# Triangular tile sums, sums and totals in a group's own turn, relu into PSUM, and the last group's rows read by SP

## The chip, the cores and the metric

One core of one Trainium2 chip runs the whole kernel. The metric is the device time of one execution in microseconds. TensorE is called PE, VectorE DVE, ScalarE ACT, GpSimd POOL and SyncE SP, as in the profile.

## The reference

100000 nodes with 48 features, 25000 edges (`src`, `dst`, sorted by `dst`), all float32. Two layers of a graph network, each with a residual:

```python
h = jnp.maximum(_layernorm(x), 0.0)
msgs = edge_weight[:, None] * (h @ w)[src]
x = x + relu(segment_sum(msgs, dst, num_segments=100000) + b)      # layer 1

h = jnp.maximum(_layernorm(x), 0.0)
tmp = jnp.concatenate([h[dst], h[src], edge_attr], axis=1)         # 48 + 48 + 32
x = x + segment_sum(relu(tmp @ W1 + b1) @ W2 + b2, dst)            # layer 2
```

## The kernel before

Only rows of nodes that an edge names are normed and multiplied. The edges lie in 196 tiles of 128, four tiles to a group (`GT`), 49 groups (`NG`). Several edges of a group can have the same `dst`. A group's `same` matrix (512 x 512, by four row tiles) says which edges share a node; multiplied with it, the messages of one node are summed, and the first edge of the node within the group gets the row number (`row`), the others a spare row. POOL then adds the sums to a table in DRAM with an accumulating indirect DMA, 128 rows in each.

**Start.** SP loads the indices, clears spare rows and loads weights. ACT issues 28 stores that fill `agg` with the bias (L407, 0.67 MB each) and computes only after that. SP waits until they have landed, then loads `ea` (L184) and the first four chunks of x (L187).

**Layer 1.** POOL gathers x rows of `src` for 13 groups ahead (`AHEAD1`, L222), waits for the filled `agg`, and then runs 49 turns (L259 to L262): four scatters of group g into `agg` (`add`, L251) and three or four gathers of later groups. `begun` (L242) spreads the gathers so that they end `LAG` = 5 turns before the last. `add` waits until the scatters of the group before have landed (L249), since the same node can be in both. For a group, DVE centres the rows (L322, L323), compares (`compare`, L318: four times 128 x 512), counts earlier edges and finishes `wh`; ACT squares, takes roots and copies results out of PSUM; PE multiplies `wh` with `same` (`node_sums`, L478), and ACT's copy of that with w (`product`, L486). The sum of group g is copied by ACT in turn g + 1, its total (`total1`) in turn g + 2.

**Middle.** When all scatters have landed, POOL gathers 196 tiles of `agg` by `src` (L230). Meanwhile the whole node table is updated in 28 chunks of 128 x 1344 in four buffers (`DENSE`): SP loads x and `agg`, DVE computes max(agg, 0) + x in one instruction on two SBUF operands (`node_chunk`, L358), SP stores the chunk to `mid` and to `out_rows` (L201, L202). DVE takes the chunks between its turns for the gathered groups; chunk 27 belongs to turn 47. POOL may hold gathers of up to `RING` = 8 groups that DVE has not centred.

**Layer 2.** POOL waits until all of `mid` is stored, gathers rows of `dst` from it (L238) for 5 groups (`AHEAD2`), waits for the stores of `out_rows`, and runs 49 turns as in layer 1, scattering into `out_rows`. PE transposes the concatenated rows, multiplies with W1, sums with `same` and multiplies with W2. Group g's `sums` and `product` come in turn g + 1, its `total2` on DVE in turn g + 2.

Every engine runs its instructions in program order, and each waits on semaphores written out by hand. SP waits at L195 for all scatters of layer 1, at L210 for those of layer 2.

## Time and profile before

| | us |
|---|---|
| median of the runs before | 1547.35 (1545.73 to 1547.4) |
| profiled execution, device time | 1544.36 |
| its span | 1542.6 |
| POOL busy | 1204.1 (78% of the span) |
| PE busy | 855.4 (55%) |
| DVE busy | 640.0 (41%) |
| ACT busy | 281.1 (18%) |
| first scatter of layer 1 starts | 71.07 |
| first gather of the middle starts | 634.74 |
| first gather of layer 2 starts | 903.60 |
| first scatter of layer 2 starts | 932.44 |

All durations come from one profiled execution. The issue of an indirect DMA counts as busy time of POOL; the issue of a plain DMA is not counted as busy on SP or ACT, its rows are marked SPq and ACTq. Between two instructions of POOL lie 0.30 us that the profile calls issue.

### The profile page before, as it was taken

How to read it: one execution, taken by the hardware profiler on the slowest of the kernel's cores; microseconds unless marked ns; L12 is line 12 of the kernel's file. 1: busy time of each engine (PE TensorE's matmuls, PEld its weight loads, DVE VectorE, ACT ScalarE, POOL GpSimd, SP SyncE). 2: the span in 40 equal slices, each digit the busy share in tenths (PEclk: the TensorE clock that was granted, in tenths of full speed). 3: DMA queues.
4: the chain of work that ended last, by engine and by line, in shares of the span. 5: the costliest groups of instructions: out<-in, count | busy, mean ns of one | idle time of the engine just before them, and what ended most of it. 6: DMA issues, size and time to landing. Idle time of an engine off the chain costs nothing.

```text
span 1542.6 us, 9591 instructions
## 1 busy us (share of the span) xinstructions
PE 855.4 (55%) x2450; PEld 389.9 (25%) x2450; DVE 640.0 (41%) x1967; ACT 281.1 (18%) x884; POOL 1204.1 (78%) x984
## 2 busy tenths in 40 slices
PE   0799554564554654000000029979788887978880
PEld 0233111111111211000000015444444444444440
DVE  2798334343343432154444555333333333333330
ACT  0444122122122211011111112111111111111110
POOL 6778888888888886777777777888888888888875
PEclk9999776776777777555555559887777777777785
DMA  8932222222222222478889831222222222222221
GB/s 349 288 87 16 15 16 16 16 15 16 15 16 15 16 16 12 137 254 307 307 305 345 297 117 15 16 16 17 16 16 16 16 16 16 17 16 16 17 14 9
DMA packets 98342, 125.06 MB, mean 81 GB/s; under 512 B 68699, under 2 KB 78751, under 8 KB 98288
## 3 DMA queue, kind: packets, MB, share of 16 engines
q0 software_dynamic: 75264, 24.15, 18.8%
q1 hardware_dynamic: 18848, 81.01, 14.6%
q10 hardware_dynamic: 4176, 19.29, 3.1%
q8 instruction: 20, 0.33, 0.1%
q14 instruction: 34, 0.28, 0.1%
HBM read 56.75 MB, written 67.63 MB: 81 GB/s over the span
## 4 chain that ended last, share of the span: by engine, by line
POOL 57%; DMA 17%; issue 16%; DVE 4%; ACTq 2%; PE 2%; ACT 1%; POOLq 0%; DVEq 0%
POOL out_rows L251 15%; POOL agg L251 14%; POOL summed_src L230 13%; DMA out_rows<-tot,row 9%; POOL cat L238 8%; DMA agg<-tot,row 8%; POOL cat L222 6%; ACTq L407 2%; DVE same L318 2%; PE ps_sum L478 1%; DVE scratch L337 1%; DMA summed_src<-agg,idx 0%; DVE wh L350 0%; ACT std L416 0%; POOLq L155 0%
## 5 line engine op out<-in xcount | busy, mean ns | idle before, releaser
L478 PE MATMUL ps_sum<-same,wh 128*49 128x512 f32 x392 | 248.5, 793 | 251.2 <-DVE wh L350 251.0
L251 POOL DMA_INDIRECT out_rows<-tot,row x196 | 310.0, 1582 | 71.7 <-issue 58.2
L251 POOL DMA_INDIRECT agg<-tot,row x196 | 307.2, 1568 | 70.1 <-issue 57.9
L322 DVE TENSOR_REDUCE total<-cat 128x4 f32<-128x192 f32 x147 | 51.7, 352 | 596.8 <-DMA cat<-mid,idx 334.8
L318 DVE TENSOR_SCALAR same<-ps_dst,dst_col 128x512 f32<-128x512 f32 x392 | 266.5, 742 | 13.1 <-PE ps_dst L472 13.0
L510 PE MATMUL ps_catT<-ident,cat 128*128 128x128 f32 x196 | 41.6, 349 | 391.4 <-DVE cat L364 391.4
L230 POOL DMA_INDIRECT summed_src<-agg,idx x196 | 206.3, 1053 | 61.2 <-issue 59.5
L222 POOL DMA_INDIRECT cat<-in_x,idx x196 | 190.3, 971 | 64.9 <-issue 48.2
L238 POOL DMA_INDIRECT cat<-mid,idx x196 | 190.0, 970 | 62.5 <-issue 47.2
L478 PE MATMUL ps_sum<-same,hid 128*128 128x512 f32 x392 | 224.1, 724 | 0.7 <-ACT hid L461 0.7
L412 ACT ACTIVATE sq<-xc 128x192 f32<-128x192 f32 x147 | 53.2, 362 | 694.3 <-DVE xc L323 694.1
L478 PEld LDWEIGHTS ps_sum<-same,wh 128*49 128x49 f32 x392 | 59.3, 164 | 437.4 <-DVE wh L350 252.3
L510 PEld LDWEIGHTS ps_catT<-ident,cat 128*128 128x128 f32 x196 | 26.6, 172 | 429.9 <-issue 318.1
L486 PEld LDWEIGHTS ps_out<-w_sb,sumT 49*128 49x128 f32 (+1 forms) x784 | 113.7, 221 | 42.3 <-issue 39.9
L486 PE MATMUL ps_out<-w_sb,sumT 49*128 49x49 f32 (+1 forms) x784 | 119.4, 301 | 0.7 <-ACT sumT L422 0.7
L472 PE MATMUL ps_dst<-dst_line,ident 49*128 49x512 f32 x196 | 109.7, 641 | 6.0 <-DVE dst_line L310 6.0
L478 PEld LDWEIGHTS ps_sum<-same,hid 128*128 128x128 f32 x392 | 88.2, 237 | 98.0 <-issue 97.0
L370 DVE SCALAR_TENSOR_TENSOR cat<-summed_src,cat 128x192 f32<-128x192 f32 x49 | 17.7, 361 | 178.7 <-DMA summed_src<-agg,idx 178.7
L436 ACT ACTIVATE scalar_scratch<-same 128x128 bf16<-128x128 f32 x147 | 59.5, 405 | 113.8 <-DVE same L318 113.8
L517 PEld LDWEIGHTS ps_hid<-w_sb,catT 128*128 128x128 f32 x392 | 65.2, 252 | 52.8 <-issue 31.6
L517 PE MATMUL ps_hid<-w_sb,catT 128*128 128x128 f32 x392 | 76.9, 357 | 0.0
L514 PE MATMUL ps_hid<-b_sb,ones 1*128 1x512 f32 x98 | 74.8, 852 | 0.0
(47 smaller groups left out, 636.9 us busy)
## 6 DMA issues: line engine op xcount, KB each, us to landing
agg<-node_x ACTq DMA_DIRECT2D x28, 672.0 KB
node_x<-in_x SPq DMA_DIRECT2D x28, 672.0 KB, 8.0
node_agg<-agg SPq DMA_DIRECT2D x28, 672.0 KB, 6.9
mid<-node_x SPq DMA_DIRECT2D x28, 672.0 KB, 3.1
out_rows<-node_x SPq DMA_DIRECT2D x28, 672.0 KB, 5.6
cat<-in_x,idx POOLq DMA_INDIRECT x196, 2.5
cat<-in_ea SPq DMA_DIRECT2D x1, 3136.0 KB, 18.6
agg<-tot,row POOLq DMA_INDIRECT x196, 3.1
```

The lines of the kernel that those rows point to most:

```text
L222: pool.indirect_dma_start(cat[:, t, D:2 * D], None, x, bass.IndirectOffsetOnAxis(ap=idx[:, g, t % GT:t % GT + 1], axis=0))\
L230: pool.indirect_dma_start(summed_src[:, g % RING, t % GT, :], None, agg, bass.IndirectOffsetOnAxis(ap=idx[:, g, t % GT:t % GT + 1], axis=0))\
L238: pool.indirect_dma_start(cat[:, t, 0:D], None, mid, bass.IndirectOffsetOnAxis(ap=idx[:, g, c:c + 1], axis=0))\
L251: pool.indirect_dma_start(to, bass.IndirectOffsetOnAxis(ap=row[:, g * GT + t:g * GT + t + 1], axis=0), tot[:, slot, t * D:(t + 1) * D], No ...
L318: last = nc.vector.tensor_scalar(same[:, k % 2, t, :], ps_dst[k % 2][:, :], dst_col[:, g, t:t + 1], None, ALU.is_equal)
L436: nc.scalar.activation(scalar_scratch[:, t * (t - 1) // 2 * P:t * (t + 1) // 2 * P], same[:, g % 2, t, 0:t * P], ACT.Copy, accum_out=n_til ...
L472: nc.tensor.matmul(ps_dst[k % 2][:, :], ident[0:NG, g:g + 1].broadcast_to([NG, P]), dst_line[:, :], start=True, stop=True).then_inc(spread, 1)
L478: last = nc.tensor.matmul(ps_sum[g % 2][0:height, :], left[:, t, :], same[:, k % 2, t, :], start=t == 0, stop=t == GT - 1)
L486: last = nc.tensor.matmul(ps_out[g % 2][:, tile(t, width)], sumT[0:height, g % 2, tile(t)], right, start=True, stop=True)
L510: last = nc.tensor.transpose(ps_catT[:, tile(t)], cat[:, g * GT + t, :], ident[:, :])
L514: nc.tensor.matmul(ps_hid[:, :], ones[:, :], b1_sb[:, :, :].rearrange("a t n -> a (t n)"), start=True, stop=False)
L517: last = nc.tensor.matmul(ps_hid[:, tile(t)], catT[:, tile(t)], w1_sb[:, :], start=False, stop=t == GT - 1)
```

## The change

- `same` is computed and used as a triangle: row tile t is compared with columns 0 to 128 (t + 1) only, and `node_sums` runs from the widest tile to the narrowest. A node's first edge still gets the contributions of its own and all later tiles.
- Sums, product and total of a group come in the group's own turn in both layers (`total2` in the next turn of DVE, after `normal`).
- The relu of a node chunk is made by ACT, from SBUF into three PSUM tiles (`relu_chunk`), and DVE adds x in three pieces from PSUM. A chunk is stored to `mid` only; `out_rows` is copied from `mid`, DRAM to DRAM, 14 chunks later (`COPY_LAG`), the last 14 after the last chunk.
- The last group's rows (`BY_SP` = 1) are no longer gathered by POOL in layer 1 (x by `src`) and layer 2 (`mid` by `dst`). SP reads, for each of 128 partitions, four indices into registers and issues four DMAs of one row of 192 bytes (`read_rows`). In layer 1 this stands after the first loads of x, in layer 2 after the copies. The 196 gathers of the middle stay on POOL.
- `AHEAD1` 13 to 12, `AHEAD2` 5 to 7, `LAG` 5 to 3.
- The 28 fills of `agg` are issued by SP, and the weight loads by ACT.

```diff
-AHEAD1, AHEAD2 = 13, 5
-LAG = 5
+AHEAD1, AHEAD2 = 12, 7
+LAG = 3
+COPY_LAG = 14
+PIECES = 3
+BY_SP = 1
...
+        def read_rows(sp, g, first, dst_of, table, last, done):
+            for p in range(P):
+                _, rows = nc.values_load_multi_w_load_instructions(
+                    idx[p:p + 1, g, first:first + GT], engines=[mybir.EngineType.SP], min_val=0, max_val=last,
+                    skip_runtime_bounds_check_because="ids name nodes of the table")
+                for t in range(GT):
+                    sp.dma_start(dst_of(g)[p:p + 1, t, :], table[bass.ds(rows[t], 1), :]).then_inc(done, 16)
...
             for c in range(DENSE):
                 load_x(c)
+            for g in range(NG - BY_SP, NG):
+                read_rows(sp, g, 0, from_src, x, N - 1, src_rows_read)
             sp.wait_ge(one.added, 16 * NT)
...
+            def copy_out(c):
+                mid_landed(c)
+                sp.dma_start(out_v[:, bass.ts(c, CHUNK * D)], mid_v[:, bass.ts(c, CHUNK * D)]).then_inc(out_stored, 16)
...
-                sp.dma_start(out_v[:, bass.ts(c, CHUNK * D)], node_x[:, s, :]).then_inc(out_stored[s], 16)
...
+                if c >= COPY_LAG:
+                    copy_out(c - COPY_LAG)
+            for c in range(NC - COPY_LAG, NC):
+                copy_out(c)
+            for g in range(NG - BY_SP, NG):
+                read_rows(sp, g, GT, from_dst, mid, NPAD - 1, dst_rows_read)
...
             def begun(g, ahead):
-                return min(NT, GT * ahead + -(-g * (NT - GT * ahead) // (NG - LAG)))
+                n = GT * (NG - BY_SP)
+                return min(n, GT * ahead + -(-g * (n - GT * ahead) // (NG - BY_SP - LAG)))
...
-                    last = nc.vector.tensor_scalar(same[:, k % 2, t, :], ps_dst[k % 2][:, :], dst_col[:, g, t:t + 1], None, ALU.is_equal)
+                    n = (t + 1) * P
+                    last = nc.vector.tensor_scalar(same[:, k % 2, t, 0:n], ps_dst[k % 2][:, 0:n], dst_col[:, g, t:t + 1], None, ALU.is_equal)
...
-                nc.vector.scalar_tensor_tensor(out=node_x[:, s, :], in0=node_agg[:, s, :], scalar=0.0, in1=node_x[:, s, :],
-                                               op0=ALU.max, op1=ALU.add).then_inc(mid_ready, 1)
+                for k in range(PIECES):
+                    part = node_x[:, s, bass.ts(k, piece)]
+                    dve.wait_ge(relu_ready, PIECES * c + k + 1)
+                    last = nc.vector.tensor_tensor(part, ps_relu[c % 2][k][:, 0:piece], part, ALU.add)
+                last.then_inc(mid_ready, 1)
...
+            def relu_chunk(c):
+                s, n = c % DENSE, c // DENSE
+                act.wait_ge(agg_loaded[s], 16 * (n + 1))
+                wait(act, mid_ready, c - 1)
+                for k in range(PIECES):
+                    nc.scalar.activation(ps_relu[c % 2][k][:, 0:piece], node_agg[:, s, bass.ts(k, piece)], ACT.Relu)\
+                        .then_inc(relu_ready, 1)
...
-                for t in range(GT):
-                    last = nc.tensor.matmul(ps_sum[g % 2][0:height, :], left[:, t, :], same[:, k % 2, t, :],
-                                            start=t == 0, stop=t == GT - 1)
+                for t in reversed(range(GT)):
+                    n = (t + 1) * P
+                    last = nc.tensor.matmul(ps_sum[g % 2][0:height, 0:n], left[:, t, :], same[:, k % 2, t, 0:n],
+                                            start=t == GT - 1, stop=t == 0)
```

## Rows read from the trace of the kernel before

**Rows 1.** The page: the chain that ended last, by engine.
```profile
POOL 57%; DMA 17%; issue 16%; DVE 4%; ACTq 2%; PE 2%; ACT 1%; POOLq 0%; DVEq 0%
```

**Rows 2.** Groups by line: busy us, mean ns of one, idle before and releaser.
```profile
L251 POOL DMA_INDIRECT out_rows<-tot,row x196 | 310.0, 1582 | 71.7 <-issue 58.2 <-DMA out_rows<-tot,row 9.3 <-DVE tot L387 4.2
...
L230 POOL DMA_INDIRECT summed_src<-agg,idx x196 | 206.3, 1053 | 61.2 <-issue 59.5 <-DMA agg<-tot,row 1.7
...
L238 POOL DMA_INDIRECT cat<-mid,idx x196 | 190.0, 970 | 62.5 <-issue 47.2 <-DMA out_rows<-tot,row 12.2 <-DMA mid<-node_x 3.0
...
L358 DVE SCALAR_TENSOR_TENSOR node_x<-node_agg,node_x 128x1344 f32<-128x1344 f32 x28 | 43.4, 1552 | 0.0
```

**Rows 3.** Timeline of POOL, start of layer 1: start us, us, instruction, idle before.
```profile
66.08 0.94 POOL L222 DMA_INDIRECT cat<-in_x,idx  x1 [1.44 <-DVE xc L323]
...
71.07 1.62 POOL L251 DMA_INDIRECT agg<-tot,row  x1 [0.30 <-issue]
...
86.22 1.61 POOL L251 DMA_INDIRECT agg<-tot,row  x1 [2.87 <-DMA agg<-tot,row]
```

**Rows 4.** Timeline of POOL: first scatters of three successive groups of layer 1.
```profile
541.77 1.61 POOL L251 DMA_INDIRECT agg<-tot,row  x1 [0.30 <-issue]
...
554.36 1.61 POOL L251 DMA_INDIRECT agg<-tot,row  x1 [0.30 <-issue]
...
565.72 1.61 POOL L251 DMA_INDIRECT agg<-tot,row  x1 [0.30 <-issue]
```

**Rows 5.** Timeline of POOL: group 45's first scatter, first gather of the middle.
```profile
597.83 1.54 POOL L251 DMA_INDIRECT agg<-tot,row  x1 [2.23 <-DMA agg<-tot,row]
...
634.74 1.02 POOL L230 DMA_INDIRECT summed_src<-agg,idx  x1 [1.74 <-DMA agg<-tot,row]
```

**Rows 6.** Timeline of DVE in the middle: one node chunk.
```profile
647.18 1.55 DVE L358 SCALAR_TENSOR_TENSOR node_x<-node_agg,node_x 128x1344 f32<-128x1344 f32 x1
```

**Rows 7.** Timeline of POOL: a gather of the middle, first gather of layer 2.
```profile
647.34 2.21 POOL L230 DMA_INDIRECT summed_src<-agg,idx  x1 [0.30 <-issue]
...
903.60 0.94 POOL L238 DMA_INDIRECT cat<-mid,idx  x1 [3.04 <-DMA mid<-node_x]
```

**Rows 8.** Timeline of POOL, layer 2: first scatter; scatters near the end.
```profile
932.44 1.70 POOL L251 DMA_INDIRECT out_rows<-tot,row  x1 [4.17 <-DVE tot L387]
...
1495.49 1.56 POOL L251 DMA_INDIRECT out_rows<-tot,row  x1 [0.30 <-issue]
1499.35 1.54 POOL L251 DMA_INDIRECT out_rows<-tot,row  x1 [2.30 <-DMA out_rows<-tot,row]
```

**Rows 9.** Timeline of SP's DMA issues: start us, us in all, instruction.
```profile
6.50 4.56 SPq L182 DMA_DIRECT2D b_sb<-in_b  x4
...
60.15 17.69 SPq L187 DMA_DIRECT2D node_x<-in_x  x4
...
649.12 0.43 SPq L202 DMA_DIRECT2D out_rows<-node_x  x1
```

**Rows 10.** Timeline of ACT's DMA issues, start of the kernel.
```profile
5.47 35.45 ACTq L407 DMA_DIRECT2D agg<-node_x  x28
```

**Rows 11.** Timeline of DVE, group 48 of layer 2, rows landed to last total.
```profile
1491.57 0.35 DVE L322 TENSOR_REDUCE total<-cat 128x4 f32<-128x192 f32 x1 [8.57 <-DMA cat<-mid,idx]
...
1492.24 2.72 DVE L318 TENSOR_SCALAR same<-ps_dst,dst_col 128x512 f32<-128x512 f32 x4
...
1495.52 0.36 DVE L387 TENSOR_TENSOR tot<-ps_out,bias 128x192 f32<-128x192 f32 x1
...
1505.47 0.36 DVE L387 TENSOR_TENSOR tot<-ps_out,bias 128x192 f32<-128x192 f32 x1 [4.72 <-issue]
```

**Rows 12.** Timeline of PE, layer 2: the eight passes of one group's node sums.
```profile
1312.16 5.87 PE L478 MATMUL ps_sum<-same,hid 128*128 128x512 f32 x8
```

**Rows 13.** DMA queues, 700 to 800 us: packets, MB, share of 16 engines; gathers.
```profile
q1 hardware_dynamic: 6021, 28.80, 78.5%
q0 software_dynamic: 2332, 1.79, 7.7%
...
summed_src<-agg,idx POOLq DMA_INDIRECT x73, 6.0
```

More of the change, by code:

```diff
@@ L164, in from_src, with chunks @@
             return cat[:, tiles(g), D:2 * D]
+        def chunks(g):
+            return range(g * NC // (NG - 1), min(NC, (g + 1) * NC // (NG - 1)))
+        def read_rows(sp, g, first, dst_of, table, last, done):
[5 more added lines that the diff above has]
+                    sp.dma_start(dst_of(g)[p:p + 1, t, :], table[bass.ds(rows[t], 1), :]).then_inc(done, 16)
         block = ctx.enter_context(nc.Block())
@@ L175, in _ @@
             sp.dma_start(agg_spare, zero).then_inc(spare_stored, 16)
[L176 to L183 removed]
+            sp.wait_ge(bias_filled, 1)
+            for c in range(NC):
+                sp.dma_start(agg_v[:, bass.ts(c, CHUNK * D)], bias_rows.rearrange("p r d -> p (r d)")).then_inc(agg_begun, 16)
             sp.dma_start(cat[:, :, 2 * D:], ea).then_inc(ea_loaded, 16)
@@ L271, in _ @@
                 gather_dst(t)
-            for s in range(DENSE):
-                pool.wait_ge(out_stored[s], 16 * len(range(s, NC, DENSE)))
+            pool.wait_ge(out_stored, 16 * NC)
             for g in range(NG):
@@ L330, in _ @@
             for g in range(NG):
-                dve.wait_ge(one.gathered[g % RING], 16 * GT * (g // RING + 1))
+                if g < NG - BY_SP:
+                    dve.wait_ge(one.gathered[g % RING], 16 * GT * (g // RING + 1))
+                else:
+                    dve.wait_ge(src_rows_read, 16 * P * GT * (g - NG + BY_SP + 1))
                 centre(one, g, from_src(g))
@@ L372, in _ @@
                     centre(src2, g, from_src(g))
-                for c in range(g * NC // (NG - 1), min(NC, (g + 1) * NC // (NG - 1))):
+                for c in chunks(g):
                     node_chunk(c)
@@ L390, in _ @@
             for g in range(NG):
-                dve.wait_ge(two.gathered[g % RING], 16 * GT * (g // RING + 1))
+                if g < NG - BY_SP:
+                    dve.wait_ge(two.gathered[g % RING], 16 * GT * (g // RING + 1))
+                else:
+                    dve.wait_ge(dst_rows_read, 16 * P * GT * (g - NG + BY_SP + 1))
                 centre(two, g, from_dst(g))
@@ L438, in _ @@
                 root(one, g)
-                if g >= 1:
-                    sums(one, g - 1, D + 1)
-                if g >= 2:
-                    total1(g - 2)
-            total1(NG - 2)
-            sums(one, NG - 1, D + 1)
-            total1(NG - 1)
+                sums(one, g, D + 1)
+                total1(g)
+            def relu_chunk(c):
[5 more added lines that the diff above has]
+                        .then_inc(relu_ready, 1)
             for g in range(NG + 1):
@@ L449, in _ @@
                     square(src2, g)
+                    for c in chunks(g):
+                        relu_chunk(c)
                 if g >= 1:
@@ L457, in _ @@
                 nc.scalar.activation(catT[:, :], ps_catT[:, :], ACT.Copy).then_inc(catT_ready, 1)
-                if g >= 1:
-                    sums(two, g - 1, HID)
                 act.wait_ge(hidden, g + 1)
                 nc.scalar.activation(hid[:, :, :].rearrange("p t d -> p (t d)"), ps_hid[:, :], ACT.Relu).then_inc(hid_ready, 1)
-            sums(two, NG - 1, HID)
+                sums(two, g, HID)
         @block.tensor
@@ L497, in _ @@
                 node_sums(one, g, g, wh[:, g % 2, :, :], D + 1)
-                if g >= 1:
-                    product(one, g - 1, w_sb[:, :], D + 1, D + 1)
                 spread_dst(g + 2)
-            product(one, NG - 1, w_sb[:, :], D + 1, D + 1)
+                product(one, g, w_sb[:, :], D + 1, D + 1)
             pe.wait_ge(consts_loaded, 16 * (3 + GT))
@@ L518, in _ @@
                 last.then_inc(hidden, 1)
-                if g >= 1:
-                    product(two, g - 1, w2_sb[:, :], HID, D)
                 pe.wait_ge(hid_ready, g + 1)
@@ L524, in _ @@
                     spread_dst(NG + g + 2)
-            product(two, NG - 1, w2_sb[:, :], HID, D)
+                product(two, g, w2_sb[:, :], HID, D)
 def kernel(x, src, dst, edge_attr_32, edge_weight, L0_gnn_w, L0_gnn_b, L1_gnn_W1, L1_gnn_b1, L1_gnn_W2, L1_gnn_b2):
```

45 lines of the change are left out of this document (20 added, 25 removed).

## The prediction

> **What bounds the kernel now.** I read the chain of work that ended last first: POOL, its own issue gaps and the DMA landings it waits for hold 90% of the chain, DVE, PE and ACT 7% [rows 1]. So the kernel is GpSimd's instruction stream, and every other engine matters only where GpSimd waits for it. The groups by line then give what GpSimd does [rows 2]: 196 scatters into each output table, 1.58 us each, and three times 196 gathers, 0.970 us each in L238 (0.94 in an undisturbed row [rows 7]). The reader should notice that the middle gathers, L230, are dearer: 1.053 us. With the 0.30 us gap before each instruction a gather costs 1.25 us. A turn of four scatters and four gathers is 554.36 - 541.77 = 12.59 us, with three gathers 565.72 - 554.36 = 11.36 us [rows 4]: four scatters cost 7.6 us, and no landing is waited for as long as three gathers lie between two groups of scatters. In the last turns no gather is left, and the wait for the landing shows: 634.74 - 597.83 = 36.9 us for four turns and the step to the next gather [rows 5]; layer 2 has the same, a 2.30 us wait before 1499.35 [rows 8]. With the last step 8.8 us (no 0.6 us of restart), a turn without gathers costs 9.4 us, 1.8 us more than its scatters.
>
> **The change part by part.**
>
> *Rows read by SP.* GpSimd loses four gathers in layer 1 and four in layer 2: 8 x 1.25 = 10.0 us. SP gets, twice, 128 register loads and 512 one-row DMAs. SP is otherwise idle there, so it costs nothing while it is in time. Layer 1: SP gets behind its four x loads at 60.15 + 17.69 = 78 us [rows 9]; group 48's sum is needed when its scatter comes, by my sum at 617 us, and a group takes 14 us from landed rows to its sum (1491.57 to 1505.83, in layer 2) [rows 11]. That leaves (603 - 78) / 512 = 1.02 us per row. Layer 2: SP starts some 30 us after the first gather of this layer and has until 599 us after it, 1.11 us per row. No row shows a DMA whose address is in a register, nor a register load. The nearest for the issue: 0.43 us for a 128-partition store (L202), and 4.56 / 4 = 1.14 us for the one-partition loads of L182 [rows 9]. The latter lie wholly inside ACT's burst of 28 issues (5.47 to 40.9 us), themselves 1.27 us each [rows 10]; I read L182 as waiting its turn behind that burst, and nobody else issues hardware DMAs where SP will read rows. I take 0.43 us and allow as much again for registers and addresses, 0.6 to 0.9 us: 310 to 460 us in all, hidden. Bounds 0.43 and 1.3 us. The Trainium skill (DMA: Bandwidth & Descriptors, "Latency and other measured facts") puts a floor of about 600 ns under a `tensor_load`; an estimate from that page is 0.15 us per row for a load of four, which would make 0.58 us, and no run here shows it.
>
> *Fewer groups ahead, LAG 3.* The gathers end one turn later, so one turn fewer per layer waits for a landing: 1.8 us each, 3.6 us. A group must now be summed within two turns of its last gather, 18.8 us, against the 14 us above.
>
> *Short turns.* Sums, product and total of a group now come in its own turn. They lie on PE, ACT and DVE. Square, variance, root, reciprocal and normal of the next group now start only when ACT has done this group's `sums`: five short instructions like the 0.35 us one at 1491.57, some 2 us with the handovers [rows 11]. Triangular sums take 5 of 8 column tiles: compare 2.72 to 1.7 us [rows 11], node sums 5.87 to 3.7 us at the slower of the paces that PE shows [rows 12]. That pays for the added waits; GpSimd's turn of 12 us still covers a PE turn of 9 to 12 us. Cost taken: 1 us at the two tails (0 to 6), nothing elsewhere.
>
> *Start of layer 1.* The 28 fills of `agg` go from ACT's queue to SP's, so ACT no longer stands until 41 us. They move the same bytes and land as they did, just before SP turns to the x loads at 60.15 [rows 9], before GpSimd is through 48 gathers. GpSimd's wait for DVE before 66.08 (1.44 us, 0.30 of it the usual gap) goes, 1.1 us [rows 3]: DVE is behind only because ACT stands. With four gathers fewer the first scatter moves from 71.07 to 65 us. Its landings then fall wholly under the loads of ea and x (before: 2.87 us idle at 86.22 [rows 3]); I keep that wait as it is, at worst 2.4 us more. Only 1.1 us of this is not counted yet.
>
> *The middle.* L358 takes two SBUF inputs and 1.55 us, 28 times. The gather that runs beside it takes 2.21 us instead of 0.94 [rows 6, 7]. All L230 together stand 206.3 - 196 x 0.944 = 21.3 us over the undisturbed price; 28 chunks at up to 2.21 - 0.94 = 1.27 us can carry nearly all of it. The new add reads PSUM and SBUF. That form exists: L387 at 1495.52 lies inside the scatter at 1495.49, which takes 1.56 us, the plain price [rows 8, 11]. So the excess goes: -20 us, if GpSimd still sets the pace. The node chunks are tied to the turns of gathers, so they speed up with it. Is there DMA time for that? Between 700 and 800 us the hardware queue moves 28.80 MB in 78.5 us of engine time, 367 GB/s; one 0.69 MB transfer is 1.9 us, a chunk of four 7.5 us, its seven gathers 0.7 us (7.7 us for 73 of them) [rows 13]: 8.2 us in a chunk's 8.6 us. It fits, barely; the first 14 chunks leave out their copy and have 1.9 us more room. At the end GpSimd waits for chunk 27's store, now 3.04 us [rows 7]: group 47's landing no longer hides behind stalled gathers (+1.3), and relu then add in pieces takes 1.4 us longer. Net -17 us (bounds -20 and -9).
>
> *Copies of mid to out.* Fourteen remain after the last store: 9.6 MB, 26 us at the rate above, begun 3 us before the first gather. GpSimd has 28 gathers, 35 us, to do first. Covered by 9 us if a DRAM-to-DRAM copy costs what a store costs, which no row shows.
>
> *Start of layer 2.* Now: 903.60 to 932.44, 28.8 us, of it 25 for 20 gathers and 3.9 waiting for the first total [rows 7, 8]. After: 35 us for 28 gathers, no wait; the eight were moved, four counted already. Gain 3.9 us.
>
> **Sum.** Gathers 10.0, turns 3.6, start 1.1, middle 17, first total 3.9, less 1 for tails: 34.6 us, say 35. The profiled execution took 1544.36 us, so 1509.4; the median of the runs is 3 us higher, 1547.35: 1512.4 us. Own range of this case: middle 9 to 20, tails 0 to 6, start -1.3 to 1.1, copies 0 to 8 us late: 1505 to 1530.
>
> **The rivals.**
>
> *Rows come late (slower).* If a row costs SP more than 1.02 us, group 48 of layer 1 isn't there, and its scatter, `one.added`, and all behind it wait. Price at L182's 1.14 us plus 0.1 for registers, 1.25 us: 640 us, 640 - 525 = 115 us in layer 1, and 640 - 569 = 71 in layer 2; 1512 + 186 = about 1698. For it: the only rows of one-partition loads, and that register work is unseen. Against: ACT's burst beside them. A milder case, 1.1 us, costs 38 and ends at 1550. Chance 0.17.
>
> *DRAM-to-DRAM copies cost double (a read and a write of the same memory).* Then the last 14 take 52 us, and the first scatter of layer 2 waits 52 - 3 + 2 - 35 = 16 us; in the second half of the middle a chunk wants 10.1 us of 8.6, up to 21 us, of which the loads issued three chunks ahead absorb about half: +26, 1538 us. The Trainium skill (DMA: Bandwidth & Descriptors, "Latency and other measured facts") speaks for it: HBM-to-HBM copies reach 207 to 214 GB/s there; by that figure the 14 take 45 us, an estimate, and the wait would be 9 us. No row here shows such a copy. Chance 0.15.
>
> *The PSUM form holds GpSimd too, or the middle becomes the transfers' or DVE's:* GpSimd leaves the middle when it did, the 17 us are lost: 1529 us. L387 speaks against it; DMA share near its limit for it. Chance 0.10.
>
> *The tails turn into waits for totals:* with PE at its slower pace a group takes 17 to 19 us from landing to total against 18.8: 5 us in layer 2 and 2 in layer 1, 1518 us. Chance 0.10. The forecast itself has 0.48.
>
> **How the numbers follow.** Forecast, tails, middle and copies hold 0.83 and all end faster; late rows hold 0.17, nearly all slower. 0.2% of this kernel, 3 us, is about what a measurement can tell from no change. Faster 0.81, same 0.02, slower 0.17. The range runs from 1503 to 1540: it holds all cases but the late rows.
>
> **What would show it.** Right: L230 at a mean near 0.95 us; the first scatters near 65 us and 35 us after the first L238 gather; three turns of 9.4 us at each layer's end; SP's rows ended before 540 and 1400 us. Wrong: a long idle on DVE before group 48's centring, released by SP's DMAs (late rows); idle of GpSimd before layer 2's first scatter, released by the copies; more than 8 us before the first L238 gather; POOL waiting for DVE or ACT totals in the last three turns.

## The result, and the profile after

The changed kernel takes 1510.89 us (median of four runs, 1506.81 to 1511.31) against 1547.0 us: ratio 0.976, 95% interval 0.974 to 0.978. Forecast were 1512.4 us and a range of 1503 to 1540. Its profiled execution took 1511.16 us, its span is 1509.0 us; before they were 1544.36 and 1542.6. I explain the 33.6 us between the spans.

The kernel after; line numbers are those of the changed kernel (L251 became L278, L222 L248, L230 L256, L238 L264, L358 L391). First the chain by engine, then GpSimd's groups by line:

```profile
POOL 60%; DMA 19%; issue 17%; DVE 1%; PE 1%; SPq 1%; POOLq 0%; ACT 0%; DVEq 0%
```
```profile
L278 POOL DMA_INDIRECT out_rows<-tot,row x196 | 307.8, 1571 | 68.9 <-issue 58.5 <-DMA out_rows<-tot,row 4.6 <-DVE tot L420 4.6
...
L256 POOL DMA_INDIRECT summed_src<-agg,idx x196 | 187.1, 955 | 61.3 <-issue 59.1 <-DMA agg<-tot,row 1.8 <-DVE xc L351 0.3
L264 POOL DMA_INDIRECT cat<-mid,idx x192 | 186.6, 972 | 66.4 <-issue 47.0 <-DMA out_rows<-tot,row 11.3 <-DMA mid<-node_x 8.2
```

The kernel is still GpSimd's instruction stream, now with 96% of the chain instead of 90% [rows 1]. The answer to the 1053 ns of the middle gathers [rows 2] is 955 ns. L264 has 192 gathers instead of 196.

The gather and DVE's adds of one node chunk, the answer to the 2.21 us of [rows 6, 7] (timelines of DVE and GpSimd):

```profile
869.05 0.62 DVE L391 TENSOR_TENSOR node_x<-ps_sum,node_x 128x448 f32<-128x448 f32 x1 [0.94 <-ACT ps_sum L485]
869.59 0.61 DVE L391 TENSOR_TENSOR node_x<-ps_out,node_x 128x448 f32<-128x448 f32 x1
```
```profile
868.79 0.94 POOL L256 DMA_INDIRECT summed_src<-agg,idx  x1 [0.30 <-issue]
870.03 0.94 POOL L256 DMA_INDIRECT summed_src<-agg,idx  x1 [0.30 <-issue]
```

By the timelines, 51 of the 196 gathers before overlap L358 and take 1.35 us on average, 2.33 at most; the other 145 take 0.947. In the changed kernel 56 overlap L391 and take 0.941 us on average, 0.95 at most.

Where GpSimd passes from stage to stage (its timeline: start, duration, idle before). The first two lines answer [rows 3], the third [rows 5], the fourth [rows 7], the rest [rows 8]:

```profile
65.61 1.62 POOL L278 DMA_INDIRECT agg<-tot,row  x1 [0.30 <-issue]
...
78.21 1.61 POOL L278 DMA_INDIRECT agg<-tot,row  x1 [0.30 <-issue]
...
625.73 1.02 POOL L256 DMA_INDIRECT summed_src<-agg,idx  x1 [1.83 <-DMA agg<-tot,row]
...
880.48 0.94 POOL L264 DMA_INDIRECT cat<-mid,idx  x1 [8.19 <-DMA mid<-node_x]
...
916.34 1.61 POOL L278 DMA_INDIRECT out_rows<-tot,row  x1 [1.14 <-DMA out_rows<-mid]
...
1464.33 1.61 POOL L278 DMA_INDIRECT out_rows<-tot,row  x1 [0.30 <-issue]
...
1473.82 1.54 POOL L278 DMA_INDIRECT out_rows<-tot,row  x1 [2.28 <-DMA out_rows<-tot,row]
...
1483.27 1.54 POOL L278 DMA_INDIRECT out_rows<-tot,row  x1 [2.34 <-DMA out_rows<-tot,row]
...
1494.94 1.54 POOL L278 DMA_INDIRECT out_rows<-tot,row  x1 [4.56 <-DVE tot L420]
```

The forecast column splits the prediction's terms by stage.

| stage, from one row of GpSimd to the next | before | after | difference | forecast |
|---|---|---|---|---|
| start to first scatter of layer 1 | 71.07 | 65.61 | -5.5 | -6.1 |
| from there to first gather of the middle | 563.7 | 560.1 | -3.6 | -1.8 |
| middle, to first gather of layer 2 | 268.9 | 254.8 | -14.1 | -17 |
| to first scatter of layer 2 | 28.8 | 35.9 | +7.0 | +6.2 |
| to the end of the span | 610.2 | 592.7 | -17.5 | -15.9 |

In layer 2, 45 turns with 164 gathers follow the first scatter (916.34 to 1464.33: 548.0 us), and three turns without gathers end the layer instead of four.

SP's rows in the changed kernel, first its timeline at the start, then the register loads (min/median/max in ns):

```profile
77.47 51.83 SPq L185 DMA_DIRECT2D cat<-in_x  x92
```
```profile
L181 SPq TENSOR_LOAD <-idx x256: 471/561/759, 76.8 to 1182.5; - x128
...
L185 SPq DMA_DIRECT2D cat<-in_x x512: 217/218/299, 77.5 to 366.9; - x171
```

92 rows in 51.83 us are 0.56 us a row. The 512 rows of layer 1 end at 367 us, of layer 2 at 1185 us, 200 us and more before they are wanted.

### The profile page after: what moved, and what is told of

The parts are those of the page before. It is cut to its first block, busy times and chain, and to the rows that moved or that the text cites. A ratio compares the mean times of both kernels' runs of the same rounds, so it can differ in the third digit from the quotient of the medians.

```text
span 1509.0 us, 13049 instructions
## 1 busy us (share of the span) xinstructions
PE 874.4 (58%) x2450; PEld 465.5 (31%) x2450; DVE 573.2 (38%) x2023; ACT 321.8 (21%) x968; POOL 1176.8 (78%) x976
## 4 chain that ended last, share of the span: by engine, by line
POOL 60%; DMA 19%; issue 17%; DVE 1%; PE 1%; SPq 1%; POOLq 0%; ACT 0%; DVEq 0%
POOL out_rows L278 16%; POOL agg L278 15%; POOL summed_src L256 12%; POOL cat L248 9%; DMA out_rows<-tot,row 8%; POOL cat L264 8%; DMA agg<-tot,row 8%; DMA out_rows<-mid 2%; PE ps_sum L520 1%; SPq L222 1%; DMA cat<-in_x,idx 1%; DMA summed_src<-agg,idx 0%; DVE same L346 0%; PE ps_dst L513 0%; DMA idx<-in_ids 0%
## 5 line engine op out<-in xcount | busy, mean ns | idle before, releaser
L520 PE MATMUL ps_sum<-same,wh 128*49 128x512 f32 (+3 forms) x392 | 217.7, 733 | 260.5 <-DVE wh L381 260.5
L278 POOL DMA_INDIRECT out_rows<-tot,row x196 | 307.8, 1571 | 68.9 <-issue 58.5
L278 POOL DMA_INDIRECT agg<-tot,row x196 | 307.7, 1570 | 65.8 <-issue 57.0
L264 POOL DMA_INDIRECT cat<-mid,idx x192 | 186.6, 972 | 66.4 <-issue 47.0
L248 POOL DMA_INDIRECT cat<-in_x,idx x192 | 187.3, 975 | 62.7 <-issue 47.0
L256 POOL DMA_INDIRECT summed_src<-agg,idx x196 | 187.1, 955 | 61.3 <-issue 59.1
L520 PE MATMUL ps_sum<-same,hid 128*128 128x512 f32 (+3 forms) x392 | 213.3, 720 | 33.6 <-ACT hid L502 33.6
L520 PEld LDWEIGHTS ps_sum<-same,wh 128*49 128x49 f32 x392 | 71.1, 196 | 395.6 <-DVE wh L381 254.0
L346 DVE TENSOR_SCALAR same<-ps_dst,dst_col 128x128 f32<-128x128 f32 (+3 forms) x392 | 188.1, 542 | 0.0
L356 DVE TENSOR_REDUCE var<-sq 128x4 f32<-128x192 f32 x147 | 51.1, 348 | 304.2 <-ACT sq L450 304.2
L460 ACT ACTIVATE sumT<-ps_sum 49x512 f32<-49x512 f32 (+1 forms) x98 | 58.2, 594 | 490.1 <-PE ps_sum L520 490.1
L520 PEld LDWEIGHTS ps_sum<-same,hid 128*128 128x128 f32 x392 | 116.3, 311 | 131.9 <-issue 76.8
L513 PE MATMUL ps_dst<-dst_line,ident 49*128 49x512 f32 x196 | 144.6, 826 | 5.9 <-DVE dst_line L336 5.9
L528 PEld LDWEIGHTS ps_out<-w_sb,sumT 49*128 49x128 f32 (+1 forms) x784 | 119.4, 224 | 80.3 <-ACT sumT L460 53.9
L557 PE MATMUL ps_hid<-w_sb,catT 128*128 128x128 f32 x392 | 89.6, 400 | 0.0
```

The costliest lines, as they stand in the source:

```text
L248: pool.indirect_dma_start(cat[:, t, D:2 * D], None, x, bass.IndirectOffsetOnAxis(ap=idx[:, g, t % GT:t % GT + 1], axis=0))\
L256: pool.indirect_dma_start(summed_src[:, g % RING, t % GT, :], None, agg, bass.IndirectOffsetOnAxis(ap=idx[:, g, t % GT:t % GT + 1], axis=0))\
L264: pool.indirect_dma_start(cat[:, t, 0:D], None, mid, bass.IndirectOffsetOnAxis(ap=idx[:, g, c:c + 1], axis=0))\
L278: pool.indirect_dma_start(to, bass.IndirectOffsetOnAxis(ap=row[:, g * GT + t:g * GT + t + 1], axis=0), tot[:, slot, t * D:(t + 1) * D], No ...
L346: last = nc.vector.tensor_scalar(same[:, k % 2, t, 0:n], ps_dst[k % 2][:, 0:n], dst_col[:, g, t:t + 1], None, ALU.is_equal)
L460: nc.scalar.activation(sumT[0:height, g % 2, :], ps_sum[g % 2][0:height, :], ACT.Copy).then_inc(layer.sumT_ready, 1)
```

## The experiments

Each kernel is the changed kernel with one edit, unless the text says more. "Wait" is the idle time that GpSimd's row shows.

**GpSimd gathers all groups.** `BY_SP = 0`.

```diff
-BY_SP = 1
+BY_SP = 0
```

> The changed kernel with BY_SP = 0: GpSimd gathers all 49 groups again, nothing is read by SP. Theory: GpSimd pays four gathers more per layer (5.0 us each layer), and since the gathers then end one turn later, one turn fewer waits for a landing (-1.8 us per layer): +3.2 us in layer 1 and +3.2 in layer 2, span 1509.0 to about 1515.4 (1513 to 1518), nothing in the middle. Rival, SP's 1024 one-row transfers slow the landings that GpSimd waits for or its own gathers: then taking them away gives part of it back and the span stays within 2 us of 1509.

Measured: 1515.03 us (ratio to before 0.980, 0.9785 to 0.9823), span 1515.3. The first gather of the middle starts at 628.93 instead of 625.73: +3.2 us, as computed. Layer 2, to the end of the span, grew by 1.1 us only, since two waits of the changed kernel, for the copies (1.14 us) and for the last total (2.3 us beyond a landing), are not there; 2.0 us more lie in the middle, in its last wait (9.48 us). The span is as expected, but in part by luck: layer 2 gave 1.1 us where 3.2 were expected, and the 2.0 us of the middle, where the edit does nothing, made up for it. SP's transfers cost GpSimd nothing that these rows show, and the rows read by SP are worth about 6 us by the spans (4 by the medians), not 10: `begun` lets the gathers end `LAG` groups before the last group *gathered*, so leaving a group to SP also brings back a turn that waits for a landing. The 10.0 and 3.6 us that the prediction counted apart are one sum, split otherwise: four turns a layer waited for a landing before the change, three do in the changed kernel, two with `BY_SP` 0 and `LAG` 3.

**Relu and add on DVE in one instruction.** The new add replaced by the old L358, and ACT's calls of `relu_chunk` taken out:

```diff
-                for k in range(PIECES):
-                    part = node_x[:, s, bass.ts(k, piece)]
-                    dve.wait_ge(relu_ready, PIECES * c + k + 1)
-                    last = nc.vector.tensor_tensor(part, ps_relu[c % 2][k][:, 0:piece], part, ALU.add)
-                last.then_inc(mid_ready, 1)
+                dve.wait_ge(agg_loaded[s], 16 * (n + 1))
+                nc.vector.scalar_tensor_tensor(out=node_x[:, s, :], in0=node_agg[:, s, :], scalar=0.0, in1=node_x[:, s, :],
+                                               op0=ALU.max, op1=ALU.add).then_inc(mid_ready, 1)
```

> The changed kernel with the node chunk as before: DVE takes max and add in one instruction on two SBUF operands, no relu on ACT, copies of mid to out as changed. Theory, the instruction on two SBUF operands holds up GpSimd's gather beside it: the gathers of the middle return to a mean of 1.05 us from 0.955, the middle (first gather of the middle to first gather of layer 2) goes from 254.8 to 269 to 272 us, less what the shorter wait for the last store gives back (up to 3 us), span about 1509 + 17 = 1526. Rival, the middle got shorter because the stores of out left it: then it stays at 254 to 258 us and the gathers at 0.96.

Measured: 1528.18 us (ratio 0.990, 0.9875 to 0.992), span 1524.3. Its group of middle gathers, and the first gather of layer 2:

```profile
L256 POOL DMA_INDIRECT summed_src<-agg,idx x196 | 208.6, 1064 | 61.2 <-issue 59.1 <-DMA agg<-tot,row 1.8 <-DVE xc L351 0.3
```
```profile
897.18 0.94 POOL L264 DMA_INDIRECT cat<-mid,idx  x1 [3.43 <-DMA mid<-node_x]
```

The gathers are back at 1064 ns, 208.6 us in all against 187.1; the middle takes 271.5 us, +16.7: 21.5 us of slower gathers less 4.8 us of a shorter wait. The rival had left it at 254 to 258 us. This is the largest single part of the gain, and it hangs on the form of DVE's work on a chunk. The edit changes three things in that form at once: where the operands lie, how long one instruction is, and its operation. The rows speak for the operands: three adds of 0.61 us with one operand in PSUM leave every gather beside them at 0.95 us or less, while instructions of 0.36 us on two SBUF operands (L351, L403) stand beside gathers of up to 1.10 us. No run tells the three apart.

**`out_rows` stored from SBUF, no copies.** In each chunk, as before the change; SP waits for all stores of mid before it reads rows:

```diff
+                sp.dma_start(out_v[:, bass.ts(c, CHUNK * D)], node_x[:, c % DENSE, :]).then_inc(out_stored4[c % DENSE], 16)
...
+                    sp.wait_ge(out_stored4[(c - 1) % DENSE], 16 * ((c - 1) // DENSE + 1))
...
-                if c >= COPY_LAG:
-                    copy_out(c - COPY_LAG)
-            for c in range(NC - COPY_LAG, NC):
-                copy_out(c)
+            for s in range(DENSE):
+                sp.wait_ge(mid_stored[s], 16 * len(range(s, NC, DENSE)))
```

> The changed kernel with out_rows stored from SBUF next to mid in each chunk, as before, and no DRAM-to-DRAM copies; relu by ACT into PSUM stays. Theory: gathers stay at 0.955 us, the middle changes by 0 to +3 us (a chunk of four transfers needs 8.2 us of the 8.6 that seven gathers give), and GpSimd's 1.1 us wait for the copies goes; span 1507 to 1512. Rival, the middle is limited by transfers and was sped up by deferring the copies: the middle grows by 8 us or more.

Measured: 1508.29 us (1505.6 to 1509.05; ratio 0.976, 0.974 to 0.978), span 1503.8. Gathers 955 ns, middle 252.2 us, its last wait 5.14 us, and no wait for copies. The transfers don't limit the middle: four transfers a chunk fit. The copies gain nothing; with them the profile is 5 us longer, the median 2.6 us, with ranges that overlap, and the ratios to the kernel before are the same. So they cost between nothing and 5 us.

**Full squares.** Every compare and node sum on all 512 columns, by this line in `compare` and in `node_sums`:

```diff
-                    n = (t + 1) * P
+                    n = GE
```

> The changed kernel with full 512 columns in compare and node sums of every tile. Theory, the triangle only matters where GpSimd waits for a total, at the end of layer 2, where two node sums of about 4.5 us would take 7 and the compare 0.8 more: the wait of 4.56 us before the last scatters grows by 3 to 6 us, span 1512 to 1515, the rest unchanged. Rival, with short turns and full squares PE's turn (sums, copy, product one after the other) becomes longer than GpSimd's 12 us and the scatters wait for totals all through layer 2: span 1530 or more.

Measured: 1510.45 us (ratio 0.978, 0.9755 to 0.980), span 1507.5: no slower than the changed kernel. Theory and rival both fail. Windows over layer 1 and layer 2 show why (length, PE busy, granted clock as a share of 2.4 GHz, DMA share, GB/s); changed kernel, full squares, and before:

```profile
100.00:600.00 500.00, 277.55 (x723) 0.60 0.24 16
950.00:1460.00 510.00, 451.08 (x1349) 0.66 0.23 16
```
```profile
100.00:600.00 500.00, 300.48 (x724) 0.76 0.25 16
950.00:1460.00 510.00, 430.84 (x1333) 0.81 0.24 16
```
```profile
100.00:600.00 500.00, 288.48 (x718) 0.74 0.23 16
950.00:1460.00 510.00, 433.88 (x1321) 0.78 0.22 16
```

With full squares PE is granted 0.81 in layer 2, with triangles 0.66, and PE is busy 431 and 451 us: less work, and longer busy. 0.66 and 0.81 are means over the stretch. If PE had one of its two levels, 1.2 and 2.4 GHz, at every moment, 2.4 was granted for a third of it with triangles and for six tenths with full squares. The node sums of layer 2, L520, over all 392 instructions, after and with full squares:

```profile
L520 PE MATMUL ps_sum<-same,hid 128*128 128x512 f32 (+3 forms) x392 | 213.3, 720 | 33.6 <-ACT hid L502 33.6
```
```profile
L520 PE MATMUL ps_sum<-same,hid 128*128 128x512 f32 x392 | 244.1, 781 | 33.6 <-ACT hid L502 33.6
```

5/8 of the columns bring 13% less busy time. At the end of layer 2, where the total is waited for, nothing is left of it: the last scatter waits 2.79 us with full squares, 4.56 us with triangles here, and 2.37 to 3.69 us in the other runs with triangles, `LAG` 3 and one group by SP. The triangle is worth nothing that these runs show.

**LAG = 5.**

```diff
-LAG = 3
+LAG = 5
```

> The changed kernel with LAG = 5 instead of 3: the gathers end two turns earlier, so two turns more per layer wait for a landing. Theory: 1.8 us a turn, +3.6 us in layer 1; in layer 2 +3.6 less the 2.3 us by which the last total now comes late (with more turns after the last gather it is in time): +1.3; span 1509.0 to about 1514. Rival, the late total of group 48 has to do with the clock or the order on ACT and not with the distance to the gathers: it stays late and layer 2 grows by the full 3.6, span 1516.

Measured: 1516.17 us (ratio 0.981, 0.979 to 0.9825), span 1515.1. Layer 1 (first scatter to first gather of the middle) took 564.1 us, +3.9, with five turns that wait instead of three. Layer 2, from its first scatter to its last, +2.0 us: no total is late, the last wait is 2.39 us. The price of a turn and the late total are as the theory has them. Where the edit does nothing, the middle took 0.9 us more and the start of layer 2 0.6 us less.

**Two groups by SP, in both layers,** `LAG` = 2, a semaphore for each group.

```diff
-BY_SP = 1
+BY1, BY2 = 2, 2
-LAG = 3
+LAG1, LAG2 = 2, 2
```

> SP reads the last two groups in both layers (1024 rows each), LAG = 2 so that the gathers end at the same turn as in the changed kernel. The rows cost SP 0.56 us each (289 us for 512). Theory, in layer 1 they begin at 77 us and end at 77 + 577 = 654 us, while group 48 is wanted near 598: the total is ready some 12 us after, at 666, the last scatter starts there instead of at 612 and layer 1 ends 54 us later than with one group less four gathers (5 us): net +50 us for layer 1. In layer 2 they begin at 892 in the old count and end 577 us later, 1469, just when group 48 is wanted: four gathers less, -5 us, within 3. Span 1509 + 50 - 5 = 1554 (1545 to 1562), with a long idle time of DVE before the centring of group 48 in layer 1 only. Rival, SP's pace changes when it has more rows (queue full, instruction loading): later in both layers, over 1565.

Measured: 1593.73 us (ratio 1.0325, 1.030 to 1.035), span 1584.5. Layer 1 is as computed: GpSimd's idle time of 55.73 us before the last turn, its scatter at 670.8 (expected 666), DVE idle 58.65 us before group 48, and the middle begins at 679.6, +53.9 us:

```profile
659.11 0.35 DVE L350 TENSOR_REDUCE total<-cat 128x4 f32<-128x192 f32 x1 [58.65 <-DMA cat<-in_x]
```

Layer 2 is not: from first to last scatter 607.5 us instead of 584.1. The rows were in time there (SP's last at 1532 us; GpSimd stood before scatter 48 from 1565 to 1571), but all of the last nine turns wait for totals:

```profile
1454.69 1.61 POOL L278 DMA_INDIRECT out_rows<-tot,row  x1 [2.42 <-DVE tot L420]
...
1469.59 1.61 POOL L278 DMA_INDIRECT out_rows<-tot,row  x1 [3.87 <-DVE tot L420]
...
1485.60 1.61 POOL L278 DMA_INDIRECT out_rows<-tot,row  x1 [3.71 <-DVE tot L420]
```

These are turns 40 to 42. `total2(g - 1)` stands on DVE behind the centring of group g. By `begun`, the last tile of group 41 is gathered after the scatters of turn 39, at 1447 us; DVE centres group 41 at 1449.97 and only then makes total 40 (1454.05), for which scatter 40 waits. My `LAG` of 2 had brought GpSimd's gathers down to two groups ahead of its scatters, and a total wants the next group's rows. The next run tests this.

**Two groups by SP, one load of eight registers per partition,** `LAG` = 3.

```diff
-                    idx[p:p + 1, g, first:first + GT], engines=[mybir.EngineType.SP], min_val=0, max_val=last,
+                    idx[p:p + 1, NG - g:NG, first:first + GT], engines=[mybir.EngineType.SP], min_val=0, max_val=last,
...
-                for t in range(GT):
-                    sp.dma_start(dst_of(g)[p:p + 1, t, :], table[bass.ds(rows[t], 1), :]).then_inc(done, 16)
+                for k in range(g):
+                    for t in range(GT):
+                        sp.dma_start(dst_of(NG - g + k)[p:p + 1, t, :], table[bass.ds(rows[k * GT + t], 1), :]).then_inc(done[k], 16)
```

> Two groups by SP in both layers, as in the run with two groups, but with one load of eight registers per partition instead of two of four, and LAG = 3, so that GpSimd's last gather is again three groups ahead. Theory on SP: 128 x (0.6 + 8 x 0.40) = 486 us per layer, so the rows of layer 1 end at about 565 us, before group 47 is wanted (about 575). Theory on the totals: a total on DVE is made after the next group's rows are centred, so what counts is how many groups GpSimd's gathers are ahead of its scatters; with LAG = 3 the waits for totals all through the last nine turns of layer 2 are gone. Then GpSimd saves four gathers and pays one more turn with a landing in each layer: -5.0 + 1.8 = -3.2 us, twice, span 1509.0 - 6.4 = 1502.6 (1500 to 1506). Rival, SP's one-row DMAs themselves slow layer 2 (their share of rings and memory): the waits for totals stay and layer 2 is longer than in the changed kernel by 10 us or more. If the eight-register load costs 1.2 us, rows of layer 1 end at 640 and layer 1 is 40 us late.

Measured: 1527.48 us (ratio 0.988, 0.986 to 0.991), span 1523.8. The totals: layer 2 takes 581.9 us from first to last scatter, 2.2 us less than with one group, where 3.2 were expected and the last scatter still waits 4.68 us. The waits through the last nine turns are gone, with the same 1024 one-row DMAs a layer, so the distance was their cause. (The form of the register load changed too, but in the run before the rows of layer 2 had been in time.) Layer 1: SP's rows and loads,

```profile
78.05 531.43 SPq L186 DMA_DIRECT2D cat<-in_x  x1024
```
```profile
L181 SPq TENSOR_LOAD <-idx x256: 707/819/997, 77.1 to 1445.2; - x128
```

A load of eight registers takes 0.82 us, one of four 0.56; 531.4 / 128 = 4.15 us a partition. I had expected 486 us in all; they end at 609 us instead of 565, one turn of layer 1 waits 21.12 us, and the layer is 15.8 us longer.

**Square of group 48 first.** On ACT, in layer 2:

```diff
-                square(two, g)
-                root(two, g)
+                if g < NG - 1:
+                    square(two, g)
+                    root(two, g)
...
+                if g == NG - 2:
+                    square(two, g + 1)
+                    root(two, g + 1)
                 sums(two, g, HID)
```

> The changed kernel with one reordering on ACT in layer 2: square and root of group 48 stand ahead of group 47's sums, where in the changed kernel they wait behind them (DVE stood 8.1 us for that square). Theory: group 48's rows reach PE about when PE is done with group 47, the last total comes 2 to 3 us earlier, the last wait of 4.56 us falls to the landing's 2.3 us; span -2.3 us, 1506.7 and nothing else changes. Rival, PE itself is the late one (its turn for group 47 ends only then): the wait falls by less than 1 us.

Measured: 1509.79 us (1508.93 to 1510.78; ratio 0.977, 0.975 to 0.979), span 1505.5. The last wait is 2.37 us instead of 4.56, as long as a landing's. But the same wait is 2.79 us with full squares, 2.49 us with stores from SBUF and 3.22 us with relu on DVE, where this order is untouched, so it differs from profile to profile, and the medians are 1 us apart with ranges that overlap. The mechanism is not refuted, and its worth is at most 2 us. PE's pace is a rival that stays open: in the changed kernel's profile the node sums of the last two groups took 4.46 and 4.63 us, and 4.63 is the longest that a group takes in it.

**Node chunks over 46 turns instead of 48.**

```diff
-            return range(g * NC // (NG - 1), min(NC, (g + 1) * NC // (NG - 1)))
+            return range(min(NC, g * NC // (NG - 3)), min(NC, (g + 1) * NC // (NG - 3)))
```

> The changed kernel with the node chunks spread over 46 instead of 48 turns, so that chunk 27 belongs to turn 45. GpSimd's 8.2 us wait at the end of the middle is, in theory, the latency of the last chunk behind the gathers of its turn (landing, relu, add, store behind copies): two turns are 10 us of gathers, so the wait falls to 0.3 to 2 us and the middle from 254.8 to 247 to 249 us; the wait for the copies does not grow by more than 1 us. Span about 1502. Rival, the middle is at the limit of its transfers (a chunk of four transfers and its gathers needs 8.2 us, now given 8.2 instead of 8.6): the last chunk comes as late as before and the wait stays over 6 us.

Measured: 1501.51 us (1501.31 to 1502.15; ratio 0.9715, 0.970 to 0.973), span 1499.1. The middle takes 247.3 us and GpSimd passes without a stop:

```profile
872.78 0.94 POOL L264 DMA_INDIRECT cat<-mid,idx  x1 [0.30 <-issue]
```

So the 8.2 us wait of the changed kernel was the latency of its last chunk, and the transfers are not the limit: the middle became shorter with the same bytes in it.

**Fills of `agg` by ACT, weights by SP,** as before the change. SP then also waits for the fills before it loads `ea`, as it did before:

```diff
+            act.wait_ge(bias_filled, 1)
+            for c in range(NC):
+                act.dma_start(agg_v[:, bass.ts(c, CHUNK * D)], bias_rows.rearrange("p r d -> p (r d)")).then_inc(agg_begun, 16)
             act.wait_ge(masks_ready, 1)
```

> The changed kernel with the 28 fills of agg issued by ACT and the weights by SP, as before: only the start differs. Theory: ACT stands until 41 us, DVE is behind, GpSimd's twelfth group of gathers waits 0.3 us for DVE, and the first scatter moves by less than 1 us because the thirteenth group, before which 1.1 us were lost, is no longer gathered ahead. So I expect +0 to +1 us at the first scatter and span 1509 to 1510: this part of the change is worth next to nothing by itself. Rival, ACT's late start leaves the totals of layer 1 behind and the second scatters wait as they did before the change (2.87 us): +2.5 us or more.

Measured: 1516.39 us (ratio 0.981, 0.979 to 0.983), span 1513.6. The first scatter starts at 71.44 us, 5.8 us later, and not at most 1:

```profile
56.85 0.94 POOL L253 DMA_INDIRECT cat<-in_x,idx  x1 [1.65 <-DVE xc L356]
66.46 0.94 POOL L253 DMA_INDIRECT cat<-in_x,idx  x1 [4.92 <-DVE xc L356]
```

DVE centres groups at 47.07, 56.22 and 65.83 us here, one in 9.4 us; before, at 46.89, 53.08 and 59.32, one in 6.2. With short turns ACT waits for PE within the turn, and the next group's square stands behind that:

```profile
55.91 4.50 PE L522 MATMUL ps_sum<-same,wh 128*49 128x512 f32 x8 [3.12 <-DVE wh L386]
```
```profile
60.45 0.59 ACT L462 ACTIVATE sumT<-ps_sum 49x512 f32<-49x512 f32 x1 [5.61 <-PE ps_sum L522]
```

So a turn of DVE, ACT and PE has grown by 3 us. A part of that is PE's clock: from 46 to 71 us it was granted 0.73 here and 1.00 before, and the triangular passes take 4.50 us where the full ones took 3.64 (at 53.03). All this is hidden only because ACT now starts at 11 us and not at 41. Neither theory nor rival had this: the move of the fills is the cover of the short turns.

**Combinations.** Two groups by SP in both layers, early chunks and the square first:

> The kernel with two groups read by SP (one load for both, LAG = 3), the node chunks over 46 turns, and group 48's square ahead of group 47's sums. If the savings add: 1509.0 - 6.4 - 9.3 (chunks over 46 turns gave a span 9.9 us shorter, of which 0.6 us are run to run) - 1 = 1492 us. Rival, chunks early and two groups clash (SP turns to the second layer's rows after the copies and group 47 is wanted 1.5 turns earlier): the last turns wait for rows, 1497 or more.

Measured: 1519.29 us (ratio 0.983, 0.981 to 0.985), span 1514.7. Layer 1 waits 21.33 us for SP's rows, 16.4 us longer than in the changed kernel, as in the run with one load. The middle (247.1 us) and layer 2 (581.7 us between its scatters) are the ones of the single edits: the savings add, the loss too.

So the last kernel has one group by SP in layer 1 and two in layer 2, one load per partition, `LAG` 3, early chunks, the square first:

```diff
-BY_SP = 1
+BY1, BY2 = 1, 2
```

> One group by SP in layer 1 (where SP has 520 us and two groups took 532 and came late), two groups in layer 2 with one load of eight registers per partition and LAG = 3, node chunks over 46 turns, group 48's square ahead of group 47's sums. Theory: each saving adds: the kernel with early chunks had a span of 1499.1 us; layer 2 loses 3.2 us (four gathers less 5.0, one turn more 1.8): 1495.9, at best 1 us less for the square: span 1494.5 to 1496.5, median near 1498, the fastest of all. Rival, the rows of layer 2 (begun near 885 and 538 us long, so ended near 1423) or the late totals hold up the last turns: 1499 or more, no gain over early chunks alone.

Measured: 1497.82 us (five runs; ratio 0.970, 0.968 to 0.972), span 1496.0, as computed, against 1501.51 us of early chunks alone. It has the lowest median here, 13 us under the changed kernel; one of its five runs took 1504.05 us, and the intervals of the two ratios overlap. Its last four turns:

```profile
1452.52 1.54 POOL L277 DMA_INDIRECT out_rows<-tot,row  x1 [2.29 <-DMA out_rows<-tot,row]
1461.96 1.54 POOL L277 DMA_INDIRECT out_rows<-tot,row  x1 [2.35 <-DMA out_rows<-tot,row]
1471.62 1.54 POOL L277 DMA_INDIRECT out_rows<-tot,row  x1 [2.58 <-DVE tot L419]
1481.95 1.54 POOL L277 DMA_INDIRECT out_rows<-tot,row  x1 [3.25 <-DVE tot L419]
```

The last two turns wait for totals, 0.3 and 0.9 us longer than a landing takes; what is left is GpSimd's own scatters.

No run undoes the short turns, or `AHEAD1` and `AHEAD2`, by themselves; what they cost or give is read from the rows of the other runs.

## Why the prediction was right, step by step

**GpSimd's stream sets the time.** Right. The gains and losses of the twelve runs are sums of its idle rows and its gathers, but for up to 3 us.

**Rows by SP.** The saving is right at 5.0 us a layer for four gathers; that it comes together with a turn was not seen, but the sum of both, 13.6 us, does not depend on it. The price of a row, taken as 0.6 to 0.9 us, is 0.56 us: 0.14 for the load and 0.40 from one DMA to the next, 0.22 of it the DMA's own issue. Reading L182's 1.14 us as its place behind ACT's burst was right in effect: a one-row DMA issues in a fifth of that when no burst is beside it. The prediction's estimate of 0.58 us a row, with the register load priced by the Trainium skill (DMA: Bandwidth & Descriptors, "Latency and other measured facts"), agrees with 0.56. But the floor of about 600 ns that this page of the Trainium skill puts under a `tensor_load` does not hold here: the 256 loads of four registers took 561 ns in the median and 471 at the least.

**Late rows.** Not here, but the mechanism and its price are shown by the run with two groups: rows past their time hold `one.added` one for one, +53.9 us for an expected 50.

**Turns and `LAG`.** 1.8 us a turn: 3.9 us for two turns in layer 1. What failed is the condition. I had compared 14 us, landed rows to total, with 18.8 us, and not seen that on DVE a total stands behind the next group's centring. With three groups of distance that costs only the late last total; with two, layer 2 was 23 us longer between its scatters, though it had four gathers fewer.

**Start.** First scatter forecast 65, measured 65.61 us. The term was right for a reason only half right: I gave the free ACT 1.1 us. With ACT not free the first scatter comes at 71.44 us, 5.8 us later and no earlier than before the change: the short turns then take back all that the four gathers save. "Cost taken: 1 us at the two tails, nothing elsewhere" was wrong for the short turns: they lengthen a turn of DVE by 3 us wherever it works at its own pace, and the edit that hides this stands beside it in the same change. On the other side, the landing of the first scatters, feared to wait up to 2.4 us more, does not wait at all (78.21, 0.30 us, against 2.87 at 86.22 [rows 3]). The loads beside it are not the same ones, as the prediction had them: `ea` no longer waits for the fills but is issued right behind them.

```profile
40.89 1.26 SPq L200 DMA_DIRECT2D cat<-in_ea  x1
```

Before the change it was issued at 59.45 us; with the fills on ACT at 60.02, and there the second scatters wait 1.37 us. That this order is the reason is not shown, since no run changes it alone.

**The middle.** The excess of the gathers went as forecast: 19.2 us (206.3 to 187.1) for a forecast of 20. The last wait grew by 5.2 us, 3.04 to 8.19, for a forecast of 2.7. Both parts of the mis-sized term are in the timelines. DVE's last add ended 0.8 us before GpSimd's last middle gather did, and ends 2.9 us after it now: 3.7 us for the 2.7 forecast. And the last store, issued at 875.17 us, is followed by the gather after 5.3 us, before the change after 3.8: 1.5 us that the prediction put at nothing.

```profile
875.17 0.34 SPq L226 DMA_DIRECT2D mid<-node_x  x1
```

In the run with stores from SBUF the same two are 0.8 and 4.3 us. But code of the middle that is the changed kernel's shows waits of 5.6 to 9.5 us in other runs, so how much of the growth is the copies queued around that store stays open.

**Copies.** The rival of double cost fell: between 880 and 916 us the hardware queue moved 9.73 MB in 76.1% of 36 us, 355 GB/s of engine time, near the 367 of loads and stores before [rows 13]. But the forecast's 26 us for the last copies were engine time and nothing else. In elapsed time, gathers beside them (13.9% of the engines), the 15 issued from 875.6 us landed near 915: 10.3 MB in 40 us, 260 GB/s. So the prediction's 9 us of cover were used up, and GpSimd waited 1.14 us. By an estimate from the 207 to 214 GB/s that the Trainium skill (DMA: Bandwidth & Descriptors, "Latency and other measured facts") gives for copies between HBM tensors in rows of 16 KiB, the wait would have been 9 us; for rows of 5376 bytes this case shows more.

**Tails.** Forecast 1 us, measured 2.3 us in the changed kernel's profile and 0.1 to 1.4 in the other profiles with `LAG` 3 and one group by SP.

**Triangles.** The step "node sums 5.87 to 3.7 us at the slower of the paces. That pays for the added waits" failed. It took one pace for both kernels, and PE was granted less of the fast clock. In layer 2 the passes of a group keep PE busy for 4.35 us on average (213.3 / 49), where before it was 4.57 (224.1 / 49); about half of the groups take 4.63 us, and about half of those before took 3.70 [rows 12 has one of the others, 5.87]:

```profile
1486.95 4.63 PE L520 MATMUL ps_sum<-same,hid 128*128 128x512 f32 x8 [0.69 <-ACT hid L502]
```
```profile
1499.89 3.70 PE L478 MATMUL ps_sum<-same,hid 128*128 128x512 f32 x8
```

The first is the changed kernel's, the second that of before. So the triangle did not pay for the added waits; GpSimd's 12 us turns and ACT's early start covered them.

**The sum.** 34.6 us forecast, 33.6 in the spans. The start gave 0.6 us less, the middle 2.9 less, the copies took 0.8 and the late last total 1.3 more than forecast. Layer 1 gave 1.8 us more, for the 2.87 us landing wait that the prediction kept is gone. Layer 2 gave 2.9 us more, of which 2.2 us are 196 scatters at 1571 ns instead of 1582 [rows 2] and 0.9 us the end after the last group's scatters, neither of which the change explains. So misses of 5.6 us one way and 4.7 the other cancel, and that the total agrees to 1 us is luck.

## What to carry to other kernels

When one engine's instruction stream is the time, price every edit by its rows: what it no longer issues, and where it stands. Look at the engine beside it as well, since DVE instructions of 1.55 us on two SBUF operands cost GpSimd's gathers 20 us here that shorter ones on PSUM and SBUF did not. A deeper pipeline that looks idle can be the cover of something: count, for each value waited for, which other group's data stand ahead of it in program order, before you take a distance away.

## What the runs showed of the hardware

- DVE's `scalar_tensor_tensor` on two SBUF operands of 128 x 1344 (1.55 us) holds up an indirect DMA that GpSimd is issuing, by 0.77 us a chunk (21.5 us for 28); three `tensor_tensor` of 128 x 448 on PSUM and SBUF (0.61 us each) do not: the 56 gathers beside them took 0.95 us at most.
- SP loads four registers from SBUF in 0.56 us and eight in 0.82 us, and issues one-row DMAs with the address in a register every 0.40 us; 512 of them beside GpSimd's gathers and scatters cost neither anything that a row shows.
- PE's granted clock fell from 0.78 to 0.66 of 2.4 GHz in layer 2 when its columns became fewer, and rose to 0.81 with the full squares: with fewer columns PE was busy longer, 451 us of 510 against 431.
- Copies between two DRAM tensors in rows of 5376 bytes took 355 GB/s of engine time, against 367 for loads and stores of chunks before; in elapsed time, beside gathers, 10.3 MB took 40 us.
